# Expert tiles of two sizes in a routed mixture-of-experts kernel

### What does this kernel compute?

```python
# x: 4 x 1024 tokens of 256; E = 8 experts, hidden 1024, the best 2 of 8 for each token; all fp32
x = x + tanh(g_xattn) * attention(layernorm(x), ctx_1024)    # 16 heads over 77 keys, softmax of |scores|
xf = layernorm(x).reshape(-1, 256)
probs = softmax(xf @ w_router)
topk_w, topk_idx = top_k(probs, 2)
weights = sum(topk_w[..., None] * one_hot(topk_idx, 8), axis=1)
h = gelu(einsum('te,ieh->tih', xf, w1) + b1)                 # w1: 8 x 256 x 1024
out = einsum('tih,ihe->tie', h, w2) + b2                     # w2: 8 x 1024 x 256
x = x + tanh(g_ffn) * sum(out * weights[..., None], axis=1)
```

### Which lines change?

The first 25 tiles (0 to 24) keep 256 rows; they are always full of one expert's rows or padded as before. The remaining rows go in 21 tiles of 128 rows: (8192 - 25 · 256) / 128 + 7 = 21. The plan that VectorE works out, which tile holds which rows of which expert, has 31 operations in place of 21. The halves of `w2` lie side by side, so that in a small tile one product of 512 columns serves hi·hi and hi·lo, with a product of 256 columns for lo·hi. In small tiles the chunks of the first layer of tile t and of the second layer of tile t-1 alternate. Small tiles are unrolled; the loop covers tiles 8 to 21. Hidden rows, transposed rows and loads of small tiles have two to four buffers in the space of the large ones.

```diff
-MAX_TILES = TOKENS * 2 // SLOTS + E - 1
+FULL_TILES = TOKENS * 2 // SLOTS - (E - 1)
+SMALL_TILES = (TOKENS * 2 - FULL_TILES * SLOTS) // P + E - 1
+MAX_TILES = FULL_TILES + SMALL_TILES
...
-LOOP_TILES = range(8, MAX_TILES - 3 - (MAX_TILES - 3) % 2)
+LOOP_TILES = range(8, FULL_TILES - 3 - (FULL_TILES - 3) % 2)
...
+                def first_small(t, e, c):
+                    q = c // PER
+                    if c == 0:
+                        ready(pe, x_lo_sb, t)
+                    if c % PER == 0:
+                        ready(pe, hid_sb, t - 1, HID_BANKS, q + 1)
+                    hi, lo = (x[t % 2].rearrange("p (i n) -> p i n", i=KC) for x in (small_x_hi, small_x_lo))
+                    n = 0
+                    for i in range(KC):
+                        for w, x in ((k.w1_hi, hi), (k.w1_hi, lo), (k.w1_lo, hi)):
+                            mm = pe.matmul(H[:, q, c % PER * P:(c % PER + 1) * P],
+                                           w[:, bass.ds(e, 1), i, c * P:(c + 1) * P].rearrange("p a n -> p (a n)"),
+                                           x[:, i], start=(n == 0), stop=(n == 3 * KC - 1))
+                            n += 1
...
+                def second_small(t, e, c):
+                    p = t % 2
+                    if c == 0:
+                        ready(pe, y_bias, t - 2, SB)
+                    if c % PER == 0:
+                        ready(pe, h_lo_sb, t, HID_BANKS, c // PER + 1)
+                    for n, (h, width) in enumerate(((small_h_hi, 2 * D), (small_h_lo, D))):
+                        mm = pe.matmul(Y[p][:, 0:width], h[p][:, c * P:(c + 1) * P],
+                                       k.w2[:, bass.ds(e, 1), c].rearrange("p a i n -> p (a i n)")[:, 0:width],
+                                       start=(c == 0 and n == 0), stop=(c == HC - 1 and n == 1), skip_group_check=True)
...
+                    elif isinstance(j, int):
+                        if small_exists(j):
+                            e = expert(pe, j)
+                        if small_exists(j - 1):
+                            e_before = expert(pe, j - 1)
+                        for c in range(HC):
+                            if small_exists(j):
+                                first_small(j, e, c)
+                            if small_exists(j - 1):
+                                second_small(j - 1, e_before, c)
+                            if c == 3 and small_exists(j + 1):
+                                turn_small(j + 1)
...
+                def finish_small_rows(t):
+                    p, h, b = small_turn(t)
+                    e = expert(dve, t)
+                    ready(dve, y_ps, t)
+                    if t < FULL_TILES + 2:
+                        dve.wait_ge(added[p], 16 * SB * len(range(p, FULL_TILES, 2)))
+                    else:
+                        dve.wait_ge(small_added[p], 16 * h)
+                    ready(dve, meta_sb, t)
+                    dve.scalar_tensor_tensor(y[:, p, 0], Y[p][:, 0:D], 1.0 / W_SCALE,
+                                             b2_b[:, bass.ds(e, 1), :].rearrange("p a d -> p (a d)"),
+                                             ALU.mult, ALU.add).then_inc(y_bias, 1)
+                    ready(dve, y_bias, t, SB, 1)
+                    dve.scalar_tensor_tensor(y[:, p, 0], Y[p][:, D:2 * D], 1.0 / W_SCALE, y[:, p, 0],
+                                             ALU.mult, ALU.add).then_inc(y_bias, 1)
+                    ready(dve, y_bias, t, SB)
+                    dve.tensor_scalar(y[:, p, 0], y[:, p, 0], small_meta(t)[:, bass.ds(e, 1)], k.gates[:, 1:2],
+                                      ALU.mult, ALU.mult).then_inc(y_sb, SB)
...
+                def scatter_small(t):
+                    p, h, b = small_turn(t)
+                    if t == FULL_TILES:
+                        ready(pool, added[0], FULL_TILES // 2, 16 * SB)
+                    else:
+                        ready(pool, small_added[1 - p], small_turn(t - 1)[1], 16)
+                    settled(pool, y_sb, t, SB)
+                    pool.indirect_dma_start(
+                        out[:, :], bass.IndirectOffsetOnAxis(ap=small_meta(t)[:, E:E + 1].bitcast(U32), axis=0),
+                        y[:, p, 0], None, compute_op=ALU.add).then_inc(small_added[p], 16)
...
-        k.w2_hi, k.w2_lo = (sb(n, [P, E, HC, D], F16) for n in ("w2_hi", "w2_lo"))
+        k.w2 = sb("w2", [P, E, HC, 2, D], F16)
+        k.w2_hi, k.w2_lo = (k.w2[:, :, :, i] for i in range(2))
```

More of the change, by code:

```diff
@@ L463, in _, with small_exists, small_turn @@
                     mm.then_inc(k.v_done, 1)
-LOOP_TILES = range(8, MAX_TILES - 3 - (MAX_TILES - 3) % 2)
-FULL_TILES_LOADED = 10
-assert EARLY_TILES < LOOP_TILES.start and EARLY_TILES <= FULL_TILES_LOADED <= min(FULL_TILES, LOOP_TILES.start + 2)
+LOOP_TILES = range(8, FULL_TILES - 3 - (FULL_TILES - 3) % 2)
+assert EARLY_TILES < LOOP_TILES.start and LATE_FULL >= 0 and FULL_TILES % 2 == 1
 def tile_exists(tile):
-    return not isinstance(tile, int) or 0 <= tile < MAX_TILES
+    return not isinstance(tile, int) or 0 <= tile < FULL_TILES
+def small_exists(tile):
+    return isinstance(tile, int) and FULL_TILES <= tile < MAX_TILES
+def small_turn(tile):
+    h = (tile - FULL_TILES) // 2
+    return tile % 2, h, h % 2
 def tile_pipeline(eng, step, first):
@@ L483, in tile_pipeline, with small_part @@
         step(s // 2, s % 2)
+def small_part(buffer, q):
+    return buffer[:, q * 2 * P:(q + 1) * 2 * P]
 def main_phase(nc, t, k, out, routed):
@@ L491, in main_phase @@
     n_bias = E * HC
-    NT = LATE_TILES + 1
+    NT = LATE_TILES
     HID_BANKS = 4
@@ L541, in main_phase @@
         past = plan_place[:, 0:NT * RUNS].rearrange("p (n r) -> p n r", r=RUNS)
-        packed_row, run_of, skipped, late, row_f, expert_f = (
-            plan_place[:, NT * RUNS + i * NT:NT * RUNS + (i + 1) * NT] for i in range(6))
+        packed_row, run_of, skipped, late, row_f, expert_f, halved = (
+            plan_place[:, NT * RUNS + i * NT:NT * RUNS + (i + 1) * NT] for i in range(7))
         upto, upto_runs = (x_norm[:, i].rearrange("p (n r) -> p n r", r=RUNS) for i in range(2))
@@ L552, in main_phase @@
             "p (c n) -> p c n", c=KC) for i in range(2))
[L553 to L556, removed]
+        hid_flat = stage[:].rearrange("p a n -> p (a n)")
+        hid = hid_flat.rearrange("p (c n) -> p c n", c=HC)
+        h_hi_flat = prob[:].rearrange("p i n -> p (i n)").bitcast(F16)
+        h_lo_flat = k.v_area[:].bitcast(F16)
+        h_hi, h_lo = (h[:, 0:2 * HC * SLOTS].rearrange("p (i c n) -> p i c n", i=2, c=HC) for h in (h_hi_flat, h_lo_flat))
+        small_h_hi, small_h_lo = (
+            [h[:, i * HC * SLOTS:i * HC * SLOTS + HC * P] for i in range(2)] for h in (h_hi_flat, h_lo_flat))
+        small_x_hi, small_x_lo = (
+            [x.rearrange("p c n -> p (c n)")[:, i * KC * P:(i + 1) * KC * P] for i in range(2)] for x in (x_hi, x_lo))
         y = prob_t[:].rearrange("p c n -> p (c n)")[:, 0:2 * SB * D].rearrange("p (i b d) -> p i b d", i=2, b=SB)
@@ L589, in main_phase @@
         added = [sem(f"added{i}") for i in range(2)]
+        small_ld = [[sem(f"small_ld{i}{b}") for b in range(2)] for i in range(2)]
+        small_added = [sem(f"small_added{i}") for i in range(2)]
         xt_done, x_hi_sb, x_lo_sb = sem("xt_done"), sem("x_hi_sb"), sem("x_lo_sb")
@@ L609, in meta_of, with small_meta @@
             return meta[:, pj]
+        def small_meta(tile):
+            p, _, b = small_turn(tile)
+            return meta[:, p + 2 * (1 - b), 0]
         def chunk_parts(turn):
@@ L624, in value_halves, with layer_halves @@
                     k.banks[0:KEYS, VALUE_BANKS[half]].rearrange("k (b h d) -> k b h d", b=2, d=DH))
-        def halves(j):
-            return [w[:, j // 2] for w in ((k.w1_hi, k.w1_lo), (k.w2_hi, k.w2_lo))[j % 2]]
+        def layer_halves(j, half):
+            hi, lo = ((k.w1_hi, k.w1_lo), (k.w2_hi, k.w2_lo))[j % 2]
+            n = hi.shape[2] // 2
+            return (*(w[:, j // 2, half * n:(half + 1) * n] for w in (hi, lo)),
+                    stage[:, half].rearrange("p (c n) -> p c n", c=n))
         with nc.Block() as block:
@@ L654, in load_tile, with load_small @@
                     load_rows(sp, k, routed, j, pj)
+                def load_small(t):
+                    before = t - 2 if t < FULL_TILES + 2 else t - 4
+                    p, h, b = small_turn(t)
+                    if t == FULL_TILES:
+                        sp.wait_ge(k.pads, 16 * (E + 1))
+                    ready(sp, xt_done, before)
+                    ready(sp, meta_sb, before)
+                    at = sp.value_load(k.row_of[0:1, t:t + 1], min_val=0, max_val=E * REGION)
+                    sp.dma_start(k.x_row[:, p, b], routed[bass.ds(at, P), :]).then_inc(small_ld[p][b], 16)
                 def step(m, par):
                     j, mj, pj = item(m, par, 2)
-                    if isinstance(j, int) and j == FULL_TILES_LOADED:
```

(158 more changed lines are left out.)

62 lines of the change are left out of this document (32 added, 30 removed).

### What does the profiler show before the change?

The page is one execution under the profiler, slowest core; times in us unless marked ns, Lnnn a source line. Parts: engine busy times, 40 slices in busy tenths (PEclk is TensorE's granted clock), DMA queues, the critical chain, the costliest instruction groups (busy, mean ns, idle before and its releaser), DMA issues.

```text
span 709.5 us, 21524 instructions
## 1 busy us (share of the span) xinstructions
PE 686.8 (97%) x6793; PEld 621.6 (88%) x6794; DVE 478.6 (67%) x1246; ACT 339.3 (48%) x708; POOL 315.4 (44%) x420
## 2 busy tenths in 40 slices
PE   8899999999999998999999999999999999999992
PEld 6799999999999987898998998998989989889882
DVE  5787888887887857786575565665755656557551
ACT  4677777777677655233243342332433423324330
POOL 7324676777765547825232232332322323323233
PEclk9999999999999999999999999999999999999997
DMA  5244545455444533373332332333323323233222
GB/s 192 64 135 135 163 138 175 149 159 178 155 131 156 167 128 120 94 175 44 55 47 45 48 52 51 45 52 54 45 45 51 49 51 45 46 59 45 48 31 30
DMA packets 53091, 64.78 MB, mean 91 GB/s; under 512 B 4577, under 2 KB 48743, under 8 KB 52903
## 3 DMA queue, kind: packets, MB, share of 16 engines
q1 hardware_dynamic: 38479, 44.89, 20.9%
q0 software_dynamic: 14448, 19.06, 16.3%
q10 hardware_dynamic: 104, 0.04, 0.0%
HBM read 38.34 MB, written 25.54 MB: 90 GB/s over the span
## 4 chain that ended last, share of the span: by engine, by line
PE 58%; POOL 2%; issue 1%; DMA 1%; DVE 0%; POOLq 0%; DVEq 0%
PE banks L1548 28%; PE banks L1526 27%; PE banks L1538 2%; POOL routed L752 1%; DMA out_dram<-prob_t,meta 1%; POOL l_exp L735 0%; POOLq L630 0%; POOL out_dram L773 0%; POOL rstd L708 0%; DVE prob_t L1167 0%; DVE prob_t L1171 0%; POOL neg_mean L705 0%; DVE best_i L1041 0%; POOL meta L761 0%; DVE chosen L1050 0%
## 5 line engine op out<-in xcount | busy, mean ns | idle before, releaser
L876 ACT ACTIVATE stage<-banks,bias_t 128x256 f32<-128x256 f32 x312 | 130.8, 470 | 267.6 <-PE banks L1526 267.6
L1526 PE MATMUL banks<-xn_t,w_hi 128*128 128x256 f16 x1248 | 207.9, 274 | 0.7 <-DVE xn_t L1156 0.6
L773 POOL DMA_INDIRECT out_dram<-prob_t,meta x74 | 117.9, 1593 | 186.1 <-DVE prob_t L1171 164.9
L1526 PE MATMUL banks<-xn_t,w_lo 128*128 128x256 f16 x624 | 170.6, 273 | 0.0
L1548 PE MATMUL banks<-w_hi,v_area 128*128 x624 | 170.1, 273 | 0.0
L1548 PE MATMUL banks<-w_hi,prob 128*128 x624 | 170.1, 273 | 0.0
L1548 PE MATMUL banks<-w_lo,prob 128*128 x624 | 170.1, 273 | 0.0
L1526 PEld LDWEIGHTS banks<-xn_t,w_hi 128*128 x1248 | 122.3, 98 | 15.5 <-issue 1.2
L1151 DVE TENSOR_TENSOR v_area<-stage,prob 128x512 f16<-128x512 f32 x156 | 108.5, 695 | 5.4
L1167 DVE SCALAR_TENSOR_TENSOR prob_t<-banks,arena 128x256 f32<-128x256 f32 x78 | 32.8, 421 | 114.1 <-PE banks L1548 112.0
L752 POOL DMA_INDIRECT routed<-row,pos x64 | 69.8, 1091 | 27.9 <-issue 14.3
(11 more groups left out here) (218 smaller groups left out, 991.0 us busy)
## 6 DMA issues: line engine op xcount, KB each, us to landing
stage<-in_L_ffn_w_dram SPq DMA_DIRECT2D x32, 512.0 KB, 4.0
x_row<-routed SPq DMA_DIRECT2D x39, 265.0 KB, 2.8
x_in<-in_x_dram SPq DMA_DIRECT2D x16, 256.0 KB, 3.4
x_res<-in_x_dram SPq DMA_DIRECT2D x16, 256.0 KB, 3.8
out_dram<-x_res SPq DMA_DIRECT2D x16, 256.0 KB, 2.7
routed<-pad_rows SPq DMA_DIRECT2D x9, 265.0 KB, 3.5
out_dram<-prob_t,meta POOLq DMA_INDIRECT x74, 3.8
routed<-row,pos POOLq DMA_INDIRECT x64, 2.8
```

The lines of the kernel that those rows point to most:

```text
L773: pool.indirect_dma_start(out[:, :], bass.IndirectOffsetOnAxis(ap=meta_of(j, pj)[:, b, E:E + 1].bitcast(U32), axis=0), y[:, pj, b], None, ...
L876: ins = act.activation(hid[:, c], H[:, q, c % PER * SLOTS:(c % PER + 1) * SLOTS], ACT.Gelu_apprx_tanh, bias=k.bias_t[:, bass.ds(e * HC + c ...
L1526: mm = pe.matmul(H[:, q, c % PER * SLOTS:(c % PER + 1) * SLOTS], w[:, bass.ds(e, 1), i, c * P:(c + 1) * P].rearrange("p a n -> p (a n)"), ...
```

### What were the times without the change?

| what | value |
|---|---|
| time, median of 3 runs (lowest to highest) | 710.87 us (709.91 to 711.79) |
| the profiled execution's own time | 711.22 us |
| its span in the profile | 709.5 us |
| TensorE matmul (PE) busy | 686.8 us, 97% of the span |
| TensorE weight load (PEld) busy | 621.6 us, 88% |
| VectorE (DVE) busy | 478.6 us, 67% |
| ScalarE (ACT) busy | 339.3 us, 48% |
| GpSimd (POOL) busy | 315.4 us, 44% |
| granted TensorE clock, mean | 0.989 of full speed |

### What happened to the run time?

Faster: a run takes 1.2% less time than it did.

The kernel takes 702.54 us (median of 4 runs, 700.66 to 703.18) against 710.43 us before (median of 4; the 710.87 us of the table is the median of the first three): a ratio of 0.9882, 95% interval 0.9856 to 0.9907. It is faster by some 8 us, where 680 us was predicted.

The account below looks back on a forecast made before the run. TensorE was taken to set the expert stage's pace: 25 large tiles, 273 us, and 21 small ones, 122 us, make 395 us, 31 us less than before. With little change elsewhere the forecast was 680 us, from 671 to 692.

Parts of the forecast that it names:

- TensorE sets the pace of the expert stage, and fewer columns mean less time: Expert stage: matmuls follow without a gap, 10.92 us for a large tile; the stage falls from 426 to 395 us.
- A product of 128 columns with weights of its own takes 55 ns, although a weight load lasts 98 ns: First layer of small tiles: weight loads overlap, so 48 products at 55 ns each take 2.6 us.
- The rival: Small tiles' first layer: short products at 98 ns, tile 7.5 us, stage 431 us, kernel 715 us; chance of slower 0.04.
- A small tile takes 5.8 us with its two register loads: Small tiles of the expert stage: 5.8 us each with the two register loads of a step, 122 us for 21.
- The allowance for address operations: First layer of small tiles: 60 ns for a product, as a 46 ns address operation may not hide behind 55 ns.
- Scatters, VectorE and buffers keep up with a small tile: Small tiles: a scatter lands in 3.8 us, VectorE has some 5 us of work, two buffers cover its lag.

### Why was the prediction wrong?

The main cause: in small tiles the pace is set by the work of TensorE's sequencer, not by its products. In each step the sequencer makes two loads of an expert's number into a register and 40 operations that work out weight addresses. With them a step takes 6.87 us, where its products need 5.50, and over 20 steps the difference of 1.37 us takes 27 us of the expected gain. With one of the two loads taken away the kernel took 687.69 us in place of 702.54; with both loads in place and constant weight addresses, so without the address operations, 674.81; with neither in the steps, 675.97. So the loads cost nothing once the address operations are gone. Whether the address operations cost nothing once both loads are gone was not run. An estimate says that they nearly would: with one load left a step took 6.10 us, and that load's operations fill some 0.6 us of it (631.4 to 632.0 us in its trace).

- TensorE sets the pace of the expert stage, and fewer columns mean less time. Right as far as products go: 25 large tiles of 10.92 us and 21 small ones of 5.50 come to 388.5 us against 426 before, a gain of 37 us. The sequencer's work took back 27 of it. The rest of the difference to the measured 8 us, about 2 us, stays open. Two waits of TensorE in large tiles that the kernel before does not have come to as much: 1.2 us for transposed rows, between 300 and 350 us, and 0.7 us for hidden rows, just ahead of the small tiles. Whether the longer plan causes the first was not tested.
- A product of 128 columns with weights of its own takes 55 ns, although a weight load lasts 98 ns. Right: six of them, between two wide products, take 0.34 us in every kernel here once the sequencer is ahead. The rival, that they go at the full 98 ns and the kernel ends at 715 us, did not come about. The Trainium skill ("TensorE: Matmul & The Clock Gate", section "Back-to-back issue gap") gives about 81 ns for each in a stream of weight loads and products of 128 columns. The traces differ: 57 ns in these runs of six, and 80 ns only behind the hole, where the sequencer, with two address operations for each three products, is not ahead.
- A small tile takes 5.8 us with its two register loads. This is the step that failed. Of the 5.8 us, 2.9 were for the short products at 60 ns, 2.6 for the wide ones, 0.2 for the transposes, and what was left for the two loads was 0.1 us. So all the work of the sequencer was put at 0.3 us above the 5.5 of the products, 0.2 for the addresses and 0.1 for the loads. It measured 1.37 us, and one load alone, with the address operations in place, 0.77 us: without it a step took 6.10 us. The excess, 21 tiles of 1.07 us, is 22.5 us, the whole distance between the predicted 680 us and 702.5. The prediction gave no reason for so small a price. The kernel before makes two loads of 0.30 us for a tile as well, and they leave no gap there, since the sequencer is 2.0 us ahead of TensorE: a large tile gives it 109 ns for each product. In a small tile it needs 0.60 us for a chunk whose products take 0.66, and it was some 0.5 us ahead when the loads began.
- The allowance for address operations, 60 ns for a product in place of 55. The worry was the right one and its form was wrong. The operations do not slow a product in the middle of a step, where the short ones keep their 57 ns. They use up the lead that would have hidden the loads: without them the sequencer began the loads 1.8 us ahead, and no hole was left. A sequencer that is busy for a sum of times should have been set beside TensorE's sum as a second engine, with loads, address operations and issue.
- Scatters, VectorE and buffers keep up with a small tile. Right: in both kernels without address operations in the steps they kept up with 5.50 us.

Two other explanations fell. The profile lays the hole on ScalarE's GELU, 17.1 us in all; with one load taken away and ScalarE's work unchanged, the first products of a step started while that GELU still ran, and the kernel took 687.69 us. And the place of the loads, just ahead of the products that need them, isn't what makes them dear: moved half a step ahead, they took the hole with them and the kernel took 702.51 us.

The change's second part, one product of 512 columns for both halves of `w2`, gives TensorE no columns back, but with the loads in place it is what makes the change a gain at all: with that product cut in two the kernel took 722.29 us, 1.4% more than before the change. It saves the sequencer 8 products, with their weight loads and address operations, in each small tile.

### What carries over to other kernels?

When tiles get smaller, count the sequencer's work for a tile (register loads, address operations, issue of products and weight loads) as if it were an engine, and set its sum beside the engine's own; what hid behind large products does not hide behind small ones. See in the trace what a register load lasts even where it shows no gap, and by how much the sequencer is ahead at that place. Where it was not ahead, here, fewer instructions were worth more than fewer columns: keeping a register one step longer gave 15 us, twice what the whole change gave. And when a register is held constant to take a load away, see whether the operations that work out addresses from it went with it, as they did here.

### What did the runs show of the hardware that was not expected?

- A load of a number into a register of TensorE's sequencer shows operations of 0.30 + 0.15 + 0.02 = 0.47 us, but taking it away saved 0.77 us for a step. The Trainium skill ("Perfetto Trace Analysis", section "Sequencer-only Instruction (DRAIN, etc)") says that a profile shows only the execution of such an operation, and not what lies before and behind it. The missing 0.30 us is in keeping with that: a load's three operations, 0.47 us by themselves, fill some 0.6 us of the trace, from 643.6 to 644.2 us.
- The releaser that the profile names need not be the one that held the engine: the hole was laid on ScalarE's GELU at the start of a step, and again on a GELU when it had moved to the middle, and with one load less the products started 0.34 us before that GELU ended. The time in which the sequencer does other things has no name in the list of waits; it shows in the rows of the sequencer's own operations.
